# Attention and FFN on eight cores: casting transfers issued one group later, the first held until group 1's own x has landed

## The chip, the cores and the metric

The kernel runs on all eight cores of one Trainium2 chip, one launch, no traffic between the cores. Each core has five engines with instruction streams of their own: TensorE (PE, matmuls; PEld is its loading of weights), VectorE (DVE), ScalarE (ACT), GpSimd (POOL) and SyncE (SP). SP and POOL also issue the DMA transfers: SP's go to queue q1, POOL's to queue q0, and the same 16 DMA engines of the core serve both. The metric is the device time of the slowest core in microseconds. Each time is of one execution, and medians of several are compared.

## The reference

One transformer layer with the norm after each part, on x of 4 sequences x 8192 rows x 1024 columns in float32: causal attention with a single head of 1024 (the projections Wq, Wk, Wv, Wo), a norm, a feed-forward part in low-rank form with GELU, a norm.

```python
q, k, v = x @ Wq, x @ Wk, x @ Wv
scores = where(causal, q @ k.T, -inf)
attn = softmax(scores / sqrt(1024))
x = layernorm(x + (attn @ v) @ Wo)
H = gelu((x @ U1) @ V1 + b1)             # 1024 -> 256 -> 4096
x = layernorm(x + (H @ U2) @ V2 + b2)    # 4096 -> 256 -> 1024
```

## The kernel before

**Tiling.** Two cores share a sequence and take turns at blocks of 128 rows, so each core owns 32 blocks, worked through in NG = 8 groups of four (512 rows). Group g needs the keys and values of 2g + 2 chunks of 512 rows. The weights are multiplied out ahead (m = Wq Wk^T, w = Wv Wo, made by the core itself), so that keys and values are x itself: scores are z x^T with z = x m, and the output is (p x) w.

**Stages of a group**, in PE's order: S(g), the score tiles (L640), with two stages of the previous group's FFN put between its last tiles (L740); the FFN of group g-1 (L717, L725, L765); transposes of the probabilities (L656) and AV(g), probabilities times x (L672); the product with w (L812), to which DVE adds the core's own x in float32 (L1148) and then norms it; z of the next group (L624); transposes of the normed rows (L831). PE writes to a ring of six PSUM banks and two more banks for sums; a bank is written again when DVE or ACT has emptied it.

**x in bf16.** Keys and values come from DRAM in bf16. Two DRAM tensors hold them: `xtb` (16 chunks, transposed, 1 MB each, for scores and z) and `xnb` (8 groups, 2 MB each, for AV). They are made from the float32 inputs `xt` and `xn` by DRAM-to-DRAM transfers that cast, issued by POOL: `cast_xt(c)` (L387, semaphore d_ct[c]) and `cast_xn(g)` (L390, d_cn[g]). Chunks 0 to 3 of `xtb` are made by the core itself.

**POOL's stream** (L430 to L445) runs over the groups. For group 0 it makes the reciprocal roots of the first norm (L418), and then issues the casts of chunks 4 and 5 and of `xnb` 0 to 2. For each of groups 1 to 5 it waits for the last score tile of S(g) (L433), issues the casts of chunks 2g+4 and 2g+5 and of `xnb` g+2, then does `second_norm` of group g-1 (reciprocal roots, and the stores of four output blocks, L427, semaphore d_out) and the roots of the first norm of group g. Groups 6 and 7 issue no casts.

**SP's stream.** Late in group 1 it waits for the last tile of chunk 3's scores (L520) and for chunks 2 and 3 in DRAM (L522), then loads group 1's own x, four transfers of 512 KB (L517, semaphore d_xo, 16 each), into `p_sb`. Then for each of groups 2 to 7 it loads the chunks for the scores (L460) and the values (L466) into a ring of five slots of 1 MB, `x_ring`. Each load first claims its slot, that is, waits until PE has used what was in it (L453); a score load also waits for its chunk's cast (L459). In group 2 a wait for d_out and the load of own x stand between the score loads and the value loads, and waits for `xnb` 0 to 2 (L537, L538) ahead of the value loads; in later groups SP waits for `xnb` g there. DVE waits for d_xo (L1141) before it adds own x.

Of the kernel before, what the change touches and what calls it, by code (L numbers as in the profile page):

```python
# [15 lines left out]
NG = 8  # L16
# [191 lines left out]
def build_program():  # L208
# [25 lines left out]
    with ctx:  # L234
# [67 lines left out]
        d_ms, d_ml, d_xo, d_c1 = S("d_ms"), S("d_ml"), S("d_xo"), S("d_c1")  # L302
# [29 lines left out]
        def cast_done(eng, piece):  # L332
            by, val = CAST[piece]
            eng.wait_ge(cast_by[by], val)
# [37 lines left out]
        def tile_full(eng, key):  # L372

            if key in RING:
                eng.wait_ge(s_full, RING[key] + 1)
                return ps[RING[key] % RB]
            eng.wait_ge(s_acc, ACC[key] + 1)
            return ps[RB + ACC[key] % 2]
# [3 lines left out]
        @blk.gpsimd  # L382
        def _(g):
            g.memset(mhalf[:, :], -0.5)
            g.drain().then_inc(s_const, 1)
            def cast_xt(c):
                g.dma_start(out=xtb.ap()[c], in_=xt_d.ap()[c]).then_inc(d_ct[c], 16)  # L387

            def cast_xn(gg):
                g.dma_start(out=xnb.ap()[gg].rearrange("e k m -> (e k) m"),  # L390
                            in_=xn_d.ap()[gg].rearrange("e k m -> (e k) m")).then_inc(d_cn[gg], 16)

            g.dma_start(out=msk[:, :], in_=msk_d.ap()[:, :]).then_inc(d_const, 16)
            g.dma_start(out=idb[:, :], in_=id_d.ap()[:, :]).then_inc(d_const, 16)
            cast_done(g, VO[11])
            cast_done(g, VO[15])
            for k in range(8):
                g.dma_start(out=u1_sb[:, k * 256:(k + 1) * 256],
                            in_=u1_d.ap()[k * 128:(k + 1) * 128, :]).then_inc(d_u1, 16)
            g.dma_start(out=b1_sb[:, :], in_=b1_d.ap()[:, :]).then_inc(d_v1, 16)  # L400
            for rc in range(2):
                g.dma_start(out=v2_sb[:, rc * 1024:(rc + 1) * 1024],
                            in_=v2_d.ap()[rc * 128:(rc + 1) * 128, :]).then_inc(d_v2, 16)
            g.dma_start(out=b2_sb[:, :], in_=b2_d.ap()[:, :]).then_inc(d_v2, 16)
            cast_done(g, Y[2])
            cast_done(g, Y[3])
            for rc in range(2):
                g.dma_start(out=v1_sb[:, rc * 4096:(rc + 1) * 4096],
                            in_=v1_d.ap()[rc * 128:(rc + 1) * 128, :]).then_inc(d_v1, 16)
            cast_done(g, Y[6])  # L410
            cast_done(g, Y[7])
            for fq in range(4):
                g.dma_start(out=u2_sb[:, fq * 2048:(fq + 1) * 2048].rearrange("p (f r) -> p f r", f=8),
                            in_=u2_d.ap()[fq * 1024:(fq + 1) * 1024, :].rearrange(
                                "(f p) r -> p f r", p=128)).then_inc(d_u2, 16)
            def rstd_of(col, s_mv, s_rs, n):
                g.wait_ge(s_mv, n)
                g.tensor_tensor(rstd[:, col:col + 1], vpe[:, col:col + 1],  # L418
                                mhalf[:, :], ALU.pow).then_inc(s_rs, 1)

            def second_norm(gi):
                for j in range(4):
                    rstd_of(4 + j, s_mv2, s_rs2, 4 * gi + j + 1)
                if gi < NG - 1:
                    for j in range(4):
                        g.wait_ge(s_ln2, 4 * gi + j + 1)
                        g.dma_start(out=out_d.ap()[4 * gi + j],  # L427
                                    in_=x1_of[gi][:, j * 1024:(j + 1) * 1024]).then_inc(d_out, 16)

            for gi in range(NG):  # L430
                if gi > 0:
                    if gi + 2 < NG:
                        tile_full(g, ("s", gi, 2 * gi + 1, 3))  # L433
                        cast_xt(2 * gi + 4)
                        cast_xt(2 * gi + 5)
                        cast_xn(gi + 2)
                    second_norm(gi - 1)
                for j in range(4):
                    rstd_of(j, s_mv1, s_rs1, 4 * gi + j + 1)
                if gi == 0:  # L440
                    cast_xt(4)
                    cast_xt(5)
                    for i in range(3):
                        cast_xn(i)
            second_norm(NG - 1)  # L445

        @blk.sync
# [108 lines left out]
        def _(t):  # L556
# [214 lines left out]
            for g in range(NG):  # L771
# [15 lines left out]
                for c in range(nt):  # L787
                    for j in range(4):
                        emptied(("t", g, c, j))
                    for e in range(2):  # L790
                        values_chunk(g, e, c)
                    if c + 2 < nt:
                        for _, j in later_turns(g, c + 2):
                            turn_tile(g, c + 2, j)
# [169 lines left out]
        def _(v):  # L964
# [116 lines left out]
            for g in range(NG):  # L1081
# [29 lines left out]
                for c in range(2, nt):  # L1111
                    for _, j in later_turns(g, c):
                        if j % 2 == 0:
                            turn_out(g, c, j)
# [120 lines left out]
```

## Time and profile before

| | us |
|---|---|
| median of 3 runs (lowest to highest) | 1667.98 (1667.39 to 1670.4) |
| profiled execution, its own time | 1671.96 |
| its span, slowest core (core 4) | 1670.4 |
| spans of the eight cores | 1658.7 to 1670.4 |
| PE busy | 1560.5 (93%) |
| DVE busy | 695.7 (42%) |
| ACT busy | 608.8 (36%) |
| POOL busy | 90.5 (5%) |
| q1 (SP), share of the DMA engines' time | 36.4%, 190.86 MB |
| q0 (POOL), share of the DMA engines' time | 20.8%, 49.93 MB |

A span runs from the first to the last instruction of a core. The page divides it into 40 equal slices of 41.8 us, and gives the busy share of each in tenths, 9 being 90% or more. The trace has the profiled execution's instructions with their start and length, what each engine waited for, and for each DMA its issue and its landing. Times within the trace count from the start of the span, and a line number is that of the kernel before.

### The profile page before, as it was taken

How to read it: one execution, taken by the hardware profiler on the slowest of the kernel's cores; microseconds unless marked ns; L12 is line 12 of the kernel's file. 1: busy time of each engine (PE TensorE's matmuls, PEld its weight loads, DVE VectorE, ACT ScalarE, POOL GpSimd, SP SyncE). 2: the span in 40 equal slices, each digit the busy share in tenths (PEclk: the TensorE clock that was granted, in tenths of full speed). 3: DMA queues.
4: the chain of work that ended last, by engine and by line, in shares of the span. 5: the costliest groups of instructions: out<-in, count | busy, mean ns of one | idle time of the engine just before them, and what ended most of it. 6: DMA issues, size and time to landing. Idle time of an engine off the chain costs nothing.

```text
span 1670.4 us, 26312 instructions; the slowest of 8 cores (1658.7 to 1670.4 us)
## 1 busy us (share of the span) xinstructions
PE 1560.5 (93%) x8507; PEld 777.4 (47%) x8672; DVE 695.7 (42%) x1410; ACT 608.8 (36%) x1237; POOL 90.5 (5%) x137
## 2 busy tenths in 40 slices
PE   7899990999999999999999999999999999999985
PEld 2455450545444544454444454544554544454432
DVE  2436240644633544533534531635431634633053
ACT  3533610463246215550244620444620244641023
POOL 0111010000100100001000000000000000001000
PEclk9999995999999999999999999999999999999998
DMA  9899999477469643477543949143048244214501
GB/s 288 273 244 177 118 120 195 153 132 144 140 194 133 145 135 126 105 86 217 175 140 116 123 141 288 51 152 138 2 147 269 102 170 152 82 52 173 155 1 51
DMA packets 72047, 242.48 MB, mean 145 GB/s; under 512 B 4960, under 2 KB 10224, under 8 KB 61296
## 3 DMA queue, kind: packets, MB, share of 16 engines
q1 hardware_dynamic: 60320, 190.86, 36.4%
q0 software_dynamic: 11600, 49.93, 20.8%
q8 instruction: 80, 1.31, 0.3%
q14 instruction: 47, 0.39, 0.1%
HBM read 252.40 MB, written 52.43 MB: 182 GB/s over the span
## 4 chain that ended last, share of the span: by engine, by line
PE 91%; another core or an unknown queue 3%; issue 2%; ACT 1%; DVE 1%; SPq 1%; DMA 1%; DVEq 0%; POOL 0%; ACTq 0%; POOLq 0%
PE ps L640 27%; PE ps L672 27%; PE ps L725 7%; PE ps L624 7%; PE ps L717 6%; PE ps L812 6%; PE ps L656 3%; PE ps L614 2%; PE ps L740 2%; PE ps L765 2%; PE ps L831 1%; SPq L485 1%; DMA x_ring<-wkt 1%; PE ps L687 0%
## 5 line engine op out<-in xcount | busy, mean ns | idle before, releaser
L672 PE MATMUL ps<-p_sb,x_ring 128*128 128x512 bf16 (+3 forms) x2247 | 462.9, 361 | 6.8 <-ACT ot L846 3.2
L640 PE MATMUL ps<-x_ring,zt 128*128 128x512 bf16 (+2 forms) x2164 | 444.9, 362 | 4.7 <-ACT zt L846 2.7
L672 PEld LDWEIGHTS ps<-p_sb,x_ring 128*128 128x128 bf16 x2304 | 217.5, 98 | 229.8 <-issue 4.9
L640 PEld LDWEIGHTS ps<-x_ring,zt 128*128 128x128 bf16 x2208 | 210.7, 98 | 230.7 <-issue 3.8
L980 DVE TENSOR_REDUCE nm<-ps 128x1 f32<-128x512 f32 (+3 forms) x288 | 185.8, 647 | 294.4 <-PE ps L640 284.6
L856 ACT ACTIVATE p_sb<-ps,nm 128x512 bf16<-128x512 f32 (+3 forms) x288 | 187.5, 651 | 253.1 <-DVE nm L980 252.7
L872 ACT ACTIVATE zt<-ps,b_sb 128x512 bf16<-128x512 f32 x256 | 169.5, 691 | 40.8 <-PE ps L717 39.3
L812 PE MATMUL ps<-wvo,ot 128*128 128x512 bf16 x500 | 113.4, 384 | 43.5 <-DVE p_sb L1148 42.5
L725 PE MATMUL ps<-zt,wf 128*128 128x512 bf16 x502 | 145.0, 379 | 4.7 <-ACT zt L872 4.2
L717 PE MATMUL ps<-p_sb,wf 128*128 128x512 bf16 x500 | 144.8, 379 | 1.5 <-DVE p_sb L1067 0.9
L1123 DVE CAST ot<-ps 128x512 bf16<-128x512 f32 x32 | 22.1, 692 | 268.0 <-PE ps L672 268.0
L846 ACT ACTIVATE zt<-ps 128x512 bf16<-128x512 f32 x64 | 38.8, 606 | 246.0 <-PE ps L624 246.0
L846 ACT ACTIVATE ot<-ps 128x512 bf16<-128x512 f32 x32 | 19.1, 597 | 287.9 <-PE ps L672 287.9
L931 ACT ACTIVATE p_sb<-ps 128x512 bf16<-128x512 bf16 (+1 forms) x144 | 75.6, 573 | 115.5 <-PE ps L656 115.4
L418 POOL TENSOR_TENSOR rstd<-vpe,mhalf 128x1 f32<-128x1 f32 x64 | 48.7, 761 | 1070.1 <-DVE vpe L1014 1070.1
L624 PE MATMUL ps<-x_ring,p_sb 128*128 128x512 bf16 x437 | 97.2, 379 | 3.8 <-ACT ot L955 1.6
L812 PEld LDWEIGHTS ps<-wvo,ot 128*128 128x128 bf16 x512 | 50.4, 99 | 103.1 <-issue 46.0
L998 DVE COPY p_sb<-ps 128x512 bf16<-128x512 bf16 (+2 forms) x144 | 53.9, 392 | 89.3 <-PE ps L656 88.0
L725 PEld LDWEIGHTS ps<-zt,wf 128*128 128x128 bf16 x512 | 50.0, 98 | 66.4 <-issue 7.4
L717 PEld LDWEIGHTS ps<-p_sb,wf 128*128 128x128 bf16 x512 | 50.0, 98 | 59.1 <-issue 1.6
L991 DVE TENSOR_SCALAR p_sb<-p_sb,fac 128x512 bf16<-128x512 bf16 (+3 forms) x288 | 74.8, 341 | 0.1
L1010 DVE BATCH_NORM_STATS2 bst<-x 128x6 f32<-128x512 f32 x112 | 72.1, 685 | 5.1
(82 smaller groups left out, 961.4 us busy)
## 6 DMA issues: line engine op xcount, KB each, us to landing
x_ring<-xtb SPq DMA_DIRECT2D x67, 1024.0 KB, 5.9
x_ring<-xnb SPq DMA_DIRECT2D x48, 1024.0 KB, 6.8
xnb<-xn POOLq DMA_DIRECT2D x8, 2048.0 KB, 53.8
x<-xo SPq DMA_DIRECT2D x24, 512.0 KB, 9.0
xtb<-xt POOLq DMA_DIRECT2D x12, 1024.0 KB, 26.3
out<-x POOLq DMA_DIRECT2D x24, 512.0 KB, 7.5
x_ring<-xnb SPq DMA_DIRECT2D x16, 768.0 KB, 5.4
wf<-wvt SPq DMA_DIRECT2D x8, 512.0 KB, 18.0
```

The lines of the kernel that those rows point to most:

```text
L624: mm = t.matmul(ps[b][:, :], m_sb[:, ec * 1024 + f * 128:ec * 1024 + (f + 1) * 128], xs[:, off + ec * 512:off + (ec + 1) * 512], start=(ec ...
L640: mm = t.matmul(ps[b][:, 0:w], zt[:, ec * 512 + j * 128:ec * 512 + (j + 1) * 128], xs[:, off + ec * 512:off + ec * 512 + w], start=(ec == ...
L672: mm = t.matmul(ps[b][:, q0:512], ring[:, off + k * step:off + k * step + 128], P[:, p0 + q0:p0 + 512], start=(c == 0 and k == 0), stop=(c ...
L717: mm = t.matmul(ps[b][:, :], v1_sb[:, rc * 4096 + fc * 128:rc * 4096 + (fc + 1) * 128], p1_sb[:, rc * 512:(rc + 1) * 512], start=(rc == 0) ...
L725: mm = t.matmul(ps[b][:, :], u2_sb[:, fc * 256 + rc * 128:fc * 256 + (rc + 1) * 128], h_sb[:, (fc % 8) * 512:(fc % 8 + 1) * 512], start=(f ...
L812: mm = t.matmul(ps[b][:, :], ot[:, e * 512 + j * 128:e * 512 + (j + 1) * 128], wvo[:, e * 1024 + h * 512:e * 1024 + (h + 1) * 512], start= ...
L856: sc.activation(blocks(c, j, w // 128), b[:, 0:w].rearrange("p (n k) -> p n k", k=128), AF.Exp, bias=nm[:, k:k + 1], scale=1.0, accum_out= ...
L872: sc.activation(h_sb[:, (fc % 8) * 512:(fc % 8 + 1) * 512], b[:, :], AF.Gelu_apprx_tanh, bias=b1_sb[:, fc:fc + 1]).then_inc(out_of["gelu"], 1)
L931: sc.activation(blocks(c, j, n), b[:, 0:n * 128].rearrange("p (n k) -> p n k", k=128), AF.Copy).then_inc(out_of["turn_act"], 1)
L980: v.tensor_reduce(nm[:, k:k + 1], src[:, 0:width(g, c, j)], AX.X, ALU.max, negate=True).then_inc(s_nm, 1)
L991: v.tensor_scalar(pv, pv, fac[:, j * 16 + ti:j * 16 + ti + 1], None, ALU.mult).then_inc(s_scaled, 1)
L1010: v.bn_stats(bst[:, j * 12 + h * 6:j * 12 + (h + 1) * 6], half(g, j, h))
```

## The change

POOL's casting transfers move. Group 0 still issues the casts of chunks 4 and 5, but no `xnb` cast. In group 1, POOL no longer waits for the last score tile; it waits until group 1's own x has landed (d_xo at 64, that is four transfers of 16) and issues `xnb` 0 to 2. In groups 2 to 6 it waits for the last score tile of the group, as before, and issues the casts of chunks 2g+2 and 2g+3 and of `xnb` g+1, that is, what the next group reads; before, groups 1 to 5 issued what the group after the next reads. SP's stream and the other engines' are as they were.

```diff
             for gi in range(NG):
                 if gi > 0:
-                    if gi + 2 < NG:
+                    if gi == 1:
+                        g.wait_ge(d_xo, 64)
+                        for i in range(3):
+                            cast_xn(i)
+                    elif gi + 1 < NG:
                         tile_full(g, ("s", gi, 2 * gi + 1, 3))
-                        cast_xt(2 * gi + 4)
-                        cast_xt(2 * gi + 5)
-                        cast_xn(gi + 2)
+                        cast_xt(2 * gi + 2)
+                        cast_xt(2 * gi + 3)
+                        cast_xn(gi + 1)
                     second_norm(gi - 1)
                 for j in range(4):
                     rstd_of(j, s_mv1, s_rs1, 4 * gi + j + 1)
                 if gi == 0:
                     cast_xt(4)
                     cast_xt(5)
-                    for i in range(3):
-                        cast_xn(i)
             second_norm(NG - 1)
```

## Rows read from the trace of the kernel before

**Rows 1.** Page, busy tenths in 40 slices of the span: PE and DMA.
```profile
PE   7899990999999999999999999999999999999985
...
DMA  9899999477469643477543949143048244214501
```
**Rows 2.** Chain that ended last, core 4, 200 to 330: start, length, what.
```profile
240.28 51.04 another core or an unknown queue
```
**Rows 3.** Waits, 200 to 330: who, for whom, us in total, times, longest.
```profile
DVE p_sb L1148 <- DMA p_sb<-xo: 51.2, 1, 51.2
...
PE ps L812 <- DVE p_sb L1148: 42.5, 1, 42.5
```
**Rows 4.** Timeline, SP: start, length, line, what, count (loads issued).
```profile
187.15 2.46 SPq L517 DMA_DIRECT2D p_sb<-xo  x4
189.76 130.51 SPq L460 DMA_DIRECT2D x_ring<-xtb  x6
...
239.61 2.48 SPq L460 DMA_DIRECT2D x_ring<-xtb  x4
...
319.94 0.32 SPq L460 DMA_DIRECT2D x_ring<-xtb  x1
```
**Rows 5.** Own x of group 1 (tile xo, 100 to 300), from issue.
```profile
DMA to landing us min/median/max: 46.8/84.0/102.3
```
**Rows 6.** Own x of group 2 (tile xo, 319 to 325), from issue.
```profile
DMA to landing us min/median/max: 8.2/10.2/11.0
```
**Rows 7.** Timeline, POOL: the casts (L387, L390) and the stores (L427).
```profile
139.72 1.58 POOL L387 DMA_DIRECT2D xtb<-xt  x2
141.28 1.51 POOL L390 DMA_DIRECT2D xnb<-xn  x3
...
181.15 0.51 POOL L390 DMA_DIRECT2D xnb<-xn  x1
...
232.50 1.25 POOL L427 DMA_DIRECT2D out<-x  x2
...
354.29 1.06 POOL L387 DMA_DIRECT2D xtb<-xt  x2 [47.12 <-PE ps L640]
```
**Rows 8.** The four early xnb casts (tile xnb, POOL, 140 to 182), from issue.
```profile
DMA to landing us min/median/max: 63.8/93.3/106.4
```
**Rows 9.** DMA queues, 200 to 260: packets, MB, share of 16 engines.
```profile
q0 software_dynamic: 248, 6.06, 90.8%
q1 hardware_dynamic: 250, 0.94, 7.1%
```
**Rows 10.** Casts of chunks 4 and 5 (tile xtb, POOL, 139 to 142), from issue.
```profile
DMA to landing us min/median/max: 35.9/40.3/44.8
```
**Rows 11.** Timeline, PE, 235 to 320: output product of group 1, first score tile after.
```profile
239.32 10.52 PE L812 MATMUL ps<-wvo,ot 128*128 128x512 bf16 x47
...
314.46 0.22 PE L640 MATMUL ps<-x_ring,zt 128*128 128x128 bf16 x1
```
**Rows 12.** Timeline, PE, 425 to 466: the same stage of group 2.
```profile
428.66 13.98 PE L812 MATMUL ps<-wvo,ot 128*128 128x512 bf16 x62
...
458.75 0.22 PE L640 MATMUL ps<-x_ring,zt 128*128 128x128 bf16 x1
```
**Rows 13.** The xnb casts of groups 2 to 5 (tile xnb, POOL, 300 on).
```profile
DMA to landing us min/median/max: 42.2/43.3/43.7
```
**Rows 14.** The score loads issued from 239.61 (tile xtb, SP), from issue.
```profile
DMA to landing us min/median/max: 59.6/63.3/65.9
```
**Rows 15.** The score load issued at 189.76 (tile xtb, SP), from issue.
```profile
DMA to landing us min/median/max: 105.6/105.6/105.6
```
**Rows 16.** The xtb casts of groups 2 to 5 (tile xtb, POOL, 300 on).
```profile
DMA to landing us min/median/max: 15.6/21.8/27.5
```
**Rows 17.** Core 0: its span, and the hole in its chain of waits.
```profile
core 0: 1660.4 us, clock 0.981
...
237.88 44.76 another core or an unknown queue
```

## The prediction, made before the changed kernel was run

> **What bounds the kernel now.** I read the page first: PE is busy nearly everywhere except in slice 6, where its digit is 0 while the DMA digit is 9 [rows 1]. So there is one hole, and in it the DMA engines are full. The chain of waits gives its size: on the slowest core, core 4, 51.04 us from 240.28 to 291.32 with no engine behind it [rows 2]. The waits of that stretch resolve it: DVE at L1148 (attention product plus own x, group 1) waits 51.2 us for the transfer of own x into `p_sb`, and PE waits 42.5 us for that DVE line, since its six ring banks are full of products that nobody empties [rows 3].
>
> Next: why is own x late? SP issues its four transfers from 187.15 [rows 4]; they take 46.8 to 102.3 us to land [rows 5], so the last one is there at about 291. The same four transfers of group 2, started when no casting transfer runs, land in 8.2 to 11.0 us [rows 6]. What stands in the way is on POOL's queue: casts of chunks 4 and 5 issued from 139.72, three 2 MB `xnb` casts from 141.28, and at the end of S(1) chunks 6 and 7 and a fourth `xnb` cast at 181.15 [rows 7]. The first `xnb` cast lands 63.8 us after its issue, at 205; the last 106.4 us, at 287.5 [rows 8]. From 200 to 260 us q0 (POOL) holds 248 packets, 6.06 MB and 90.8% of the DMA time, q1 (SP) 250 packets, but 0.94 MB and 7.1% [rows 9]. The two queues take turns packet by packet, 24 KB against 4 KB on average: SP gets 0.94 MB in 60 us, 16 GB/s. Own x is 2 MB, and that is the whole stall.
>
> **The change, part by part.** It takes from POOL's stream three `xnb` casts ahead of group 1, and two `xtb` and one `xnb` cast at the end of group 1's scores. It adds a wait of POOL on own x of group 1, behind which the three `xnb` casts go out; the others move one group later (end of S of groups 2 to 6). The bytes are the same.
>
> *Own x.* Up to 185 us nothing changes: chunk 5's cast, issued about 140.8, lands after 44.8 us [rows 10], at 185.6. SP's issue at 187.15 thus meets an empty q0. Bounds: 11.0 us to landing [rows 6] and 102.3 as now [rows 5]. I take 11, since with the casts gone the state is that of group 2: own x is there at about 200, against DVE's need at 240.
>
> *The stage.* PE starts group 1's output product at 239.32 and the scores of group 2 at 314.46: 75.1 us [rows 11]. In group 2 the same stage, with the same loops, runs from 428.66 to 458.75: 30.1 us [rows 12]. The gain of core 4 is 75.1 - 30.1 = **45.0 us**. It is less than the 51.2 us wait because PE had already put 10.5 us of the product into free banks [rows 11]. S(2) then starts at 239.3 + 30.1 = 269.4.
>
> *The wait on POOL.* It ends at about 200. Behind it on POOL stand the held casts, then the reciprocal roots and the output stores of group 0, which go out from 232.50 [rows 7], when AV(1) has let DVE make their input. The wait is covered by some 30 us and costs nothing; if own x came after that, group 0's second norm on DVE would be late too, and the same us are paid once more at most.
>
> *The held casts.* After the wait POOL issues 6 MB. In group 2, 4 MB (two chunks, one `xnb`) are issued from 354.29 [rows 7], the third of them 1 us later, and that lands after 42.2 to 43.7 us [rows 13]: 43 to 45 us in all. Two MB more cost 20.6: between the landings at 205 and 287.5 three `xnb` and two chunks, 8 MB, went through, 10.3 us each [rows 8]. So they end at 200 + 44 + 20.6 = 264 to 265. SP's wait for them sits behind the last score load of group 2, which claims the slot of the first tile of S(2), free 319.94 - 314.46 = 5.5 us into S(2) [rows 4, 11], so at 275. Covered by 10 us, and the values are read only after S(2) and the FFN.
>
> *What now meets them.* The four 1 MB score loads issued at 239.61 [rows 4] share the engines with the held casts until about 264. Now they land 59.6 to 65.9 us after issue [rows 8, 14], so from 299.2 to 307.5, 11.7 to 20 us after the last cast, with the rest of own x and chunk 4 ahead of them. An upper bound for the first is therefore 264.6 + 11.7 = 276, against its need at 275; the others come 2.8 us apart, faster than a tile of S(2) reads them (5.5 us for the first, narrow one). Bounds: 0 and 2 us; I take 0, since at least 1 MB fewer stands ahead. Chunk 4's load is issued at 189.76, right behind own x. Its bounds: now it lands 105.6 us later [rows 15], at 295.4, 4 us after own x, which would be 204; or, if the casts overtake it whole, 1 MB at 16 GB/s [rows 9], 62 us after 200, 262, against z at 239.3 + 14.0 = 253 [rows 12]: 0 and 9 us. I take 0, the queue's own order.
>
> *Casts one group later.* In groups 2 to 6 two chunks and one `xnb` cast go out at the end of S, as in 2 to 5 today, for the next group instead of the one after. Those chunks land 15.6 to 27.5 us after issue [rows 16]. Chunk 2g+2 is first read by z: in group 2 at 428.66 + 13.98 = 442.6 [rows 12], 88 us after the issue at 354.29 [rows 7], less 8 us for the load (as long as a load of own x [rows 6]). Cover 80 us against 15.6, and in later groups AV, which lies between, has more chunks; cost nothing. The new casts in group 6 fall in a stretch like those of 2 to 5.
>
> The Trainium skill speaks against this part ("DMA: Bandwidth & Descriptors", Rules for kernel authors): to overlap a DMA with compute one issues it early and waits for it late. By that rule holding the casts and moving them later can only expose them, and the time would be 1668 or more. No row here supports it: the early issue is what the hole of 51 us goes with.
>
> *Sum.* The profiled execution took 1671.96 us (span 1670.4, core 4), 4 us over the median 1667.98. 1671.96 - 45.0 = 1627.0; from the median, 1667.98 - 45.0 = **1623 us**. No other core takes over: core 0 has a span of 1660.4 and a hole of 44.76 [rows 17], so it gains 6.3 us less than core 4 but starts 10 us lower.
>
> **Rivals.** (1) *The held casts starve S(2).* Casts and score loads still take turns; if the casts lasted as long as now, to 287.5, the first score load would land at 299, 24 us late: 1623 + 24 = 1647. It decides from casts that end after about 266. For it: the 16 GB/s [rows 9]. Against: only 6 MB go out after 200, where 8 MB are still to come now. (2) *Nothing moves.* The change doesn't do what it says: own x is held by something else than the casts, or the wait is replaced at once by another that ends near 290: 1668. For it: chunk 4's load and the four others also land only near 300 [rows 14, 15]. Against: 8.2 to 11.0 us in group 2 [rows 6]. (3) *Slower: casts come too late for the next group.* Place: SP's wait for chunk 2g+2 ahead of its score load, behind which all later loads queue; z waits. A chunk that lands L us after its cast's issue stalls group 2 by L - 80. The gain is gone at L = 125; at L = 140 it is 60 - 45 = 15 us worse than before, 1683. For it: a cast behind others took 106.4 us [rows 8]. Against: 15.6 to 27.5 us at this very place, with nothing ahead in q0 [rows 16].
>
> **How the numbers follow.** Forecast 1623: 0.88. Rival 1 (1627 to 1647): 0.07. Rival 2: 0.03. Rival 3: 0.02. A difference under 0.2% (3.3 us) can't be told from no change in this kernel. Faster 0.95, same 0.03, slower 0.02. Range: below, 6 us for the scatter of executions (1667.4 to 1670.4, and 1671.96 in the profile): 1617; above, the 9 us bound of chunk 4's load: with 1 us of scatter 1633. It holds nearly all of the forecast's 0.88 and the mild end of rival 1.
>
> **What would show it.** Right: slice 6 of PE is 9; L1148 has no wait for own x; own x lands by 205; the `xnb` casts go out at about 200 and have landed by 265; L812 to L640 in group 1 is about 30 us; chunks 6 and 7 are cast at about 309, 45 us before 354. Wrong: if PE at L624 or L640 waits between 253 and 290 for a load (rival 1, or chunk 4's), if L1148 still waits (rival 2), or if z of groups 3 to 7 waits (rival 3).

## The result, and the profile after

The changed kernel takes 1627.2 us, the median of four executions from 1626.8 to 1627.7, against 1669.1 (1667.4 to 1670.4) in the same comparison: ratio 0.975, 95% interval 0.9733 to 0.9767. Two more executions, in which the cores of one die or of both were granted a lower clock, took 1820.8 and 1937.9 us, and one execution each of the first three experiments below and of the last went the same way (1793.7 to 1900.7 us); every time compared here is of an execution without that. Its profiled execution took 1627.65 us, with a span of 1626.1 on the slowest core, now core 0. Line numbers behind POOL's loop are two higher than before: L814 is the output product, L642 the score tiles, L674 AV, L1150 the sum with own x.

The page first, PE, clock and DMA in 40 slices, now of 40.7 us:

```profile
PE   6899999999999999999999999999999999999985
...
PEclk9999999999999999999999999999999999999998
DMA  9899696665465613739146565346457244215401
```

Slice 6 of PE, 0 before [rows 1], is 9. Of the DMA digits, slices 4 and 6 were 9 and are 6. The granted clock of PE has lost its one dip; before, its row was:

```profile
PEclk9999995999999999999999999999999999999998
```

The timeline of PE in group 1's last stage (start, length, line, operation, count):

```profile
241.56 13.98 PE L814 MATMUL ps<-wvo,ot 128*128 128x512 bf16 x62
...
271.65 0.22 PE L642 MATMUL ps<-x_ring,zt 128*128 128x128 bf16 x1
```

The stage takes 30.1 us, as in group 2 before [rows 12], instead of 75.1 [rows 11]. In the waits of 200 to 330 (who, for whom, us in total, times, longest) the two lines that named the hole [rows 3] are gone. What is left of the sum with own x is this one:

```profile
DVE p_sb L1150 <- PE ps L814: 2.0, 2, 1.0
```

DVE now waits for PE's product, and not for own x. Own x itself, from issue to landing, against 46.8 to 102.3 us before [rows 5]:

```profile
DMA to landing us min/median/max: 3.7/5.8/7.7
```

POOL's timeline shows the held casts, released by that landing, and the next casts, released by S(2):

```profile
191.69 1.51 POOL L390 DMA_DIRECT2D xnb<-xn  x3 [47.28 <-DMA p_sb<-xo]
...
311.47 1.06 POOL L387 DMA_DIRECT2D xtb<-xt  x2 [50.97 <-PE ps L642]
```

Three landings from issue, in this order: the three held `xnb` casts; the four score loads of S(2) issued from 241.85; the chunk casts of groups 2 to 6.

```profile
DMA to landing us min/median/max: 23.8/42.8/62.3
...
DMA to landing us min/median/max: 17.5/22.9/27.4
...
DMA to landing us min/median/max: 16.0/22.0/27.1
```

The held casts are done at 192.7 + 62.3 = 255.0; the first score load lands at 259.4, and the last at 271.0, 0.7 us before S(2) begins. The chunk casts land as quickly as those at the end of S did before [rows 16], and no PE wait for a load is left from 200 to 1600.

### The profile page after: what moved, and what is told of

Its sections match the earlier page's. It is cut to its first block, busy times and chain, and to the rows that moved or that the text cites. A ratio compares the mean times of both kernels' runs of the same rounds, so it can differ in the third digit from the quotient of the medians.

```text
span 1626.1 us, 26313 instructions; the slowest of 8 cores (1620.1 to 1626.1 us)
## 1 busy us (share of the span) xinstructions
PE 1558.3 (96%) x8507; PEld 777.4 (48%) x8672; DVE 695.7 (43%) x1410; ACT 608.8 (37%) x1237; POOL 91.2 (6%) x137
## 4 chain that ended last, share of the span: by engine, by line
PE 94%; issue 2%; ACT 1%; DMA 1%; DVE 1%; DVEq 0%; SPq 0%; ACTq 0%
PE ps L674 28%; PE ps L642 28%; PE ps L727 7%; PE ps L626 7%; PE ps L814 7%; PE ps L719 7%; PE ps L658 4%; PE ps L616 2%; PE ps L742 2%; PE ps L767 2%; PE ps L604 1%; PE ps L833 1%; DMA wf<-wkt 1%; PE ps L689 0%; ACT zt L874 0%
## 5 line engine op out<-in xcount | busy, mean ns | idle before, releaser
L674 PE MATMUL ps<-p_sb,x_ring 128*128 128x512 bf16 (+3 forms) x2247 | 462.9, 361 | 6.8 <-ACT ot L848 3.2
L642 PE MATMUL ps<-x_ring,zt 128*128 128x512 bf16 (+2 forms) x2164 | 444.9, 362 | 4.7 <-ACT zt L848 2.7
L674 PEld LDWEIGHTS ps<-p_sb,x_ring 128*128 128x128 bf16 x2304 | 217.5, 98 | 229.8 <-issue 4.9
L642 PEld LDWEIGHTS ps<-x_ring,zt 128*128 128x128 bf16 x2208 | 210.7, 98 | 230.6 <-issue 3.8
L814 PE MATMUL ps<-wvo,ot 128*128 128x512 bf16 x500 | 111.0, 379 | 0.8 <-issue 0.2
L814 PEld LDWEIGHTS ps<-wvo,ot 128*128 128x128 bf16 x512 | 49.8, 98 | 58.6
```

Source lines behind the costliest of these rows:

```text
L642: mm = t.matmul(ps[b][:, 0:w], zt[:, ec * 512 + j * 128:ec * 512 + (j + 1) * 128], xs[:, off + ec * 512:off + ec * 512 + w], start=(ec == ...
L674: mm = t.matmul(ps[b][:, q0:512], ring[:, off + k * step:off + k * step + 128], P[:, p0 + q0:p0 + 512], start=(c == 0 and k == 0), stop=(c ...
L814: mm = t.matmul(ps[b][:, :], ot[:, e * 512 + j * 128:e * 512 + (j + 1) * 128], wvo[:, e * 1024 + h * 512:e * 1024 + (h + 1) * 512], start= ...
```

## The experiments

Each was timed beside the kernel before.

**The wait taken away.** The casts keep their new groups, but the three held ones go out at the end of S(1).

```diff
-                        g.wait_ge(d_xo, 64)
+                        tile_full(g, ("s", 1, 3, 3))
```

> The changed kernel, but POOL waits for the last score tile of S(1) instead of group 1's own x, so that the three xnb casts go out at about 180, ahead of own x (182 to 187). Theory (casts in front of own x make the hole, packet by packet): the casts run from about 185 to 247; until then SP gets 16 GB/s, so some 0.95 MB of own x's 2 MB, the rest at 260 GB/s: it lands at about 252, L1148 waits 10 to 12 us for it. In the kernel before a wait of 51 us cost 45, as PE fills free banks first, so the cost is about 5: 1632 us (1629 to 1637). Rival (fewer casts in group 1 are what helps, the wait is idle): 1627. Rival (the wait is the whole gain): 1668.

Measured: 1629 us, ratio 0.977 (0.9753 to 0.9786), an interval that overlaps the changed kernel's. Landings from issue on the slowest core, core 2: first own x (issued 179.4 to 180.8), then the three casts (179.8 to 180.8); and PE's timeline:

```profile
DMA to landing us min/median/max: 5.4/42.5/69.3
...
DMA to landing us min/median/max: 27.2/46.8/67.6
```

```profile
238.87 10.52 PE L814 MATMUL ps<-wvo,ot 128*128 128x512 bf16 x48
251.15 3.61 PE L814 MATMUL ps<-wvo,ot 128*128 128x512 bf16 x16 [1.75 <-DVE p_sb L1150]
...
272.73 0.22 PE L642 MATMUL ps<-x_ring,zt 128*128 128x128 bf16 x1
```

As the theory has it, own x is stuck until the casts end (248.4) and lands 1.7 us later, at 250.1. But that is only some 10 us after DVE wants it, and PE fills free banks until 249.4: the hole is 1.75 us, the stage 33.9 us against 30.1. On cores 0, 4 and 6 the stage takes 33.0 to 33.6 us; on the four odd cores DVE waits some 4 us for own x, PE not at all, and the stage takes 30.1. So the wait alone is worth 3 to 4 us on half of the cores and nothing on the others. Most of the gain is in place without it, since 6 MB instead of 10 MB of casts stand in group 1's way.

**The hold alone.** The order of the kernel before, except that `xnb` 0 to 2 go out behind the wait on own x, with chunks 6, 7 and `xnb` 3 right behind.

```diff
-                        tile_full(g, ("s", gi, 2 * gi + 1, 3))
+                        if gi == 1:
+                            g.wait_ge(d_xo, 64)
+                            for i in range(3):
+                                cast_xn(i)
+                        else:
+                            tile_full(g, ("s", gi, 2 * gi + 1, 3))
                         cast_xt(2 * gi + 4)
...
                     cast_xt(5)
-                    for i in range(3):
-                        cast_xn(i)
```

> The kernel before with the three xnb casts held until own x has landed, but the casts of chunks 6 and 7 and of xnb 3 right behind them, and the later ones two groups ahead as in the kernel before. Theory: own x lands by 195 and L1148 doesn't wait; 10 MB of casts run without a pause from about 195 to 300 (10.3 us per MB). The four score loads issued at about 240 take turns with them, 8 KB against 32 KB, 26 GB/s: the first lands at about 281 (needed 275 to 277), the second only when the casts end, at about 302 (needed 281). Stall in S(2) some 22 us: 1650 us (1640 to 1655). Rival (the hold alone brings the gain): 1627. Rival (score loads get a fair share of bytes beside casts): 1627 to 1630.

Measured: 1648 us, ratio 0.9881 (0.9865 to 0.9898). PE's waits from 200 to 330; the landings of the four score loads issued from 238.80; and the queues from 245 to 290 (packets, MB, share of 16 engines):

```profile
PE ps L643 <- DMA x_ring<-xtb: 19.5, 2, 18.2
```

```profile
DMA to landing us min/median/max: 36.2/60.7/66.4
```

```profile
q0 software_dynamic: 192, 4.72, 89.0%
q1 hardware_dynamic: 192, 1.44, 13.3%
```

Own x lands in at most 10.3 us, and the stall has moved to S(2), 19.5 us where some 22 were expected. The last two rows are the mechanism: 192 packets of one queue, 192 of the other, while the bytes stand at 3.3 to 1. The first load needs 36.2 us for 1 MB, the others come only when the casts have ended at 295.3.

**Small cast packets.** The kernel before with its casts in the old order, each cut into rows.

```diff
-                g.dma_start(out=xtb.ap()[c], in_=xt_d.ap()[c]).then_inc(d_ct[c], 16)
+                g.dma_start(out=xtb.ap()[c].rearrange("(s p) f -> p s f", p=16),
+                            in_=xt_d.ap()[c].rearrange("(s p) f -> p s f", p=16)).then_inc(d_ct[c], 16)
...
-                g.dma_start(out=xnb.ap()[gg].rearrange("e k m -> (e k) m"),
-                            in_=xn_d.ap()[gg].rearrange("e k m -> (e k) m")).then_inc(d_cn[gg], 16)
+                g.dma_start(out=xnb.ap()[gg].rearrange("e (s p) m -> p (e s) m", p=16),
+                            in_=xn_d.ap()[gg].rearrange("e (s p) m -> p (e s) m", p=16)).then_inc(d_cn[gg], 16)
```

> The kernel before, order of the casts untouched, but each cast's access pattern is cut so that a packet is one row (2 KB written for xnb, 8 KB for xtb, instead of 32 KB). Theory (turns per packet): own x's 32 packets of 4 KB per engine meet 32 packets of 2 KB, so it lands some 20 to 25 us after its issue, by about 212, and L1148 doesn't wait: 1627 us, up to 1632 if the score loads meet xtb packets. Rival (shares go by bytes or by queue, whatever the packet): own x lands at about 290 as before, 1668.

Measured: 1633 to 1645 us in three executions, ratio 0.982 (0.9785 to 0.9854). Own x, issued from 178.93, and the queues from 185 to 205:

```profile
DMA to landing us min/median/max: 13.4/18.7/22.5
```

```profile
q0 software_dynamic: 659, 1.32, 57.6%
q1 hardware_dynamic: 614, 2.49, 42.7%
```

No cast was moved and no wait added, and own x lands in 22.5 us, by 205.4, with 1.9 times the bytes of the casts beside it. So the turns went by packets, and not by bytes. On six of the eight cores the span is 1622.2 to 1624.8 us, as in the changed kernel. The remaining 6 us of the profiled execution lie on the other two cores, and in another place: the output stores of group 0 stand behind all of the casts on q0 and land only 64 us after issue; SP waits 27.4 us for them, its value loads come late, meet the next casts, and AV(2) waits. The execution of 1645 us has no trace, and its further 11 us stay open. SP's waits, 200 to 330, and PE's, 200 to 420:

```profile
SPq L534 <- DMA out<-x: 27.4, 1, 27.4
```

```profile
PE ps L673 <- DMA x_ring<-xnb: 6.3, 1, 6.3
```

**Large packets of own x.** The other side of the same turn: own x in DRAM as rows of 16 KB. (In this kernel the core's own rows in chunks 2 and 3 are group 0's instead of group 1's, so what it computes is not the layer; the work is the same.)

```diff
-    xo_d = nc.dram_tensor("xo", [32, 128, 1024], F32, kind="ExternalInput")
+    xo_d = nc.dram_tensor("xo", [8, 128, 4096], F32, kind="ExternalInput")
...
-                for j in range(4):
-                    s.dma_start(out=dst[:, j * 1024:(j + 1) * 1024],
-                                in_=xo_d.ap()[4 * g + j]).then_inc(d_xo, 16)
+                s.dma_start(out=dst[:, :], in_=xo_d.ap()[g]).then_inc(d_xo, 16)
...
-                    v.wait_ge(d_xo, 64 * g)
+                    v.wait_ge(d_xo, 16 * g)
...
```

> The kernel before, order of the casts untouched, but own x lies in DRAM as one row of 16 KB per partition and group and is loaded by one DMA, so that its packets are 16 KB instead of 4 KB. Theory (turns per packet): own x of group 1 is 8 packets per engine, each behind one cast packet of about 4.3 us: it lands some 35 us after its issue, at about 222, before DVE needs it at 240. Then the same turns hit the chunks: chunk 4 (8 packets) lands at about 257 (needed 253), the next at about 288 when the casts end (needed 279), so 10 to 20 us of stall show at z and S(2) instead: 1642 us (1635 to 1650). Rival (shares by bytes or queue): own x lands at about 290, 1668.

Measured: 1647 us, ratio 0.988 (0.9865 to 0.9895). Own x from issue (190.51); the queues from 200 to 230; PE's waits from 200 to 330:

```profile
DMA to landing us min/median/max: 50.3/50.3/50.3
```

```profile
q0 software_dynamic: 99, 2.72, 78.0%
q1 hardware_dynamic: 97, 1.59, 20.6%
```

```profile
PE ps L622 <- DMA x_ring<-xtb: 20.0, 1, 20.0
```

Again packet for packet, 99 to 97, but SP now gets 1.59 MB in 30 us, 53 GB/s, against the 16 GB/s of [rows 9]. Own x lands at 240.8, in time; the hole opens at the next load in the queue, chunk 4's, which z needs. From issue to landing it took 15 us longer than expected: 50.3 us over 8 packets is 6.3 us a turn, where I had counted 4.3 for the cast packet alone. The 16 KB packet's own part is 1.0 us (an estimate: 20.6% of 16 times 30 us, over 97 packets). And in the first 9.5 us, from 190.5 to 200, the turns were not even, with 40 packets of q0 to 18 of q1. What is left of the 15 us stays open.

**Later casts.** The changed kernel with the casts of groups 2 to 6 behind the output stores, in AV: the third rival of the prediction, made real.

```diff
-                    elif gi + 1 < NG:
-                        tile_full(g, ("s", gi, 2 * gi + 1, 3))
+                    second_norm(gi - 1)
+                    if gi > 1 and gi + 1 < NG:
                         cast_xt(2 * gi + 2)
                         cast_xt(2 * gi + 3)
                         cast_xn(gi + 1)
-                    second_norm(gi - 1)
```

> The changed kernel, but in groups 2 to 6 the casts go out behind the output stores of the previous group (in AV) instead of at the end of S: in group 2 at about 380 instead of 311. Theory: chunk 6's cast lands 16 us later, at 396, against z at 400; its load then takes turns with the casts of chunk 7 and of xnb 3, 8 packets per engine behind one cast packet of 4.9 us each, until the casts end at about 423: it lands at about 425, so z of group 3 waits some 25 us. In group 3 the same (casts 540 to 583, load in at 585, z at 573) costs 12, in group 4 some 4, later nothing, as AV grows: 1627 + 41 = 1668 us (1658 to 1672). Rival (only the landing of the cast counts, 396 + 8 against 400): 1632. Rival (lateness is hidden by the ring's loads ahead): 1627.

Measured: 1763.6 us, ratio 1.0575 (1.0559 to 1.059), far beyond what was expected. PE's waits over the whole span; and the queues from 795 to 820, in AV(4):

```profile
PE ps L673 <- DMA x_ring<-xnb: 85.0, 5, 26.6
PE ps L625 <- DMA x_ring<-xtb: 42.6, 2, 27.4
```

```profile
q0 software_dynamic: 115, 2.72, 95.5%
q1 hardware_dynamic: 117, 0.23, 4.7%
```

The second line is what the theory foresaw: z of groups 3 and 4 waits 27.4 and 15.2 us for its chunk, against 25 and 12. The first it had missed: from group 4 on AV loads values while it runs, in packets of 2 KB, and beside the casts they get 0.23 MB in 25 us, 9 GB/s. Together the two lines are 127.6 of the 136 us by which this kernel is slower than the changed one.

**A longer hold.** The changed kernel with the three held casts behind the output stores of group 0, at about 237 instead of 191.

```diff
-                    if gi == 1:
-                        g.wait_ge(d_xo, 64)
-                        for i in range(3):
-                            cast_xn(i)
-                    elif gi + 1 < NG:
+                    if gi > 1 and gi + 1 < NG:
...
                     second_norm(gi - 1)
+                    if gi == 1:
+                        g.wait_ge(d_xo, 64)
+                        for i in range(3):
+                            cast_xn(i)
```

> The changed kernel, but the three held xnb casts go out behind the output stores of group 0 (about 239) instead of when own x has landed (about 191). Theory: they run from about 243 to 305. The four score loads issued at about 241 have the engines to themselves for a few us, so the first lands in time (about 247); the others get 8 KB a turn: the second at about 286 (needed 281), the third when the casts end, at about 306 (needed 288). S(2) stalls some 17 us: 1644 us (1637 to 1650); own x and L1148 as in the changed kernel. Rival (any time after own x will do): 1627.

Measured: 1656 us, ratio 0.9928 (0.9908 to 0.9948). PE's waits from 200 to 330, and the four score loads issued from 238.79:

```profile
PE ps L642 <- DMA x_ring<-xtb: 25.5, 2, 15.2
```

```profile
DMA to landing us min/median/max: 45.1/68.4/73.2
```

The direction is right, the size was not: the first load did not slip in ahead. The stores were still running (the last landed at 244.4) and the casts followed at once, so it landed at 283.9 and S(2) waited 10 us for it, and then 15.2 for the second. Holding the casts longer only moves them in front of the next urgent load.

## Why the prediction was right

**What bounds the kernel, and why.** The hole was the wait for own x, and it is gone. That turns go by packets was read from [rows 9]; the second to fifth experiments each show it, with loads in packets of 8, 4, 16 and 2 KB, by counts that are equal or, with small cast packets, within 7%, while both queues have work. The one exception seen is the start of own x in 16 KB packets, above.

**The stage: 45.0.** It shrank to 30.1 us, as taken from group 2. The 45.0 were read from two timelines and are right, but the reason that I gave for their being less than 51.2 is not: less 10.5 that would be 40.7. PE itself waits 42.5 us [rows 3], from 249.84 to 292.38. The other 2.5 us are clock, which the prediction does not mention: after this standstill the rest of the product ran at a granted clock of 0.50, the level of 1.2 GHz, where the part ahead of it and z behind it had 1.00, 2.4 GHz. It took 5.8 us, up to z; group 2's product takes 13.8 up to z (428.66 to 442.47), so after its first 10.5 it has 3.3 left. From the kernel before (stretch, length, PE busy and instructions, granted clock, DMA share, GB/s):

```profile
core 4: us, PE busy (x), PEclk, DMA share, GB/s
239.32:249.84 10.52, 10.47 (x49) 1.00 1.01 121
292.38:297.00 4.62, 4.40 (x10) 0.50 0.98 293
298.19:306.00 7.81, 7.81 (x38) 1.00 0.32 125
```

Core 4 went from a span of 1670.4 to 1623.2; over the eight cores the mean span fell from 1665.8 to 1623.9, 41.9 us. Core 0, which I had below core 4 (1622 against 1625), ended the slowest at 1626.1, because its output product began at 241.56, 4.6 us later than in the profiled execution before (236.92 on that core). That skew comes from ahead of the stage and no run explains it.

**Own x, held casts, score loads.** Own x: 7.7 us against the 11 taken. The wait on POOL ended at 191, not 200, since SP's issue came earlier on this core (182). The casts then took 63.3 us from the first issue, against 64.6. The first score load came 4.4 us after the last cast, within the bound of 11.7, and nearly 18 us ahead of its need (5.5 us into S(2), at 277). Chunk 4's load landed right behind own x, so its 9 us bound stayed empty. The terms put at nothing did cost nothing.

**What was off** is small and is the last step of the sum: the number. I took 45.0 us off the median, 1667.98, and forecast 1623; off the profiled execution, which had the hole of 51 us, it gives 1627.0, and 1626.8 to 1627.7 were measured. The 45.0 are those of one of the cores with a long hole. In that execution the stage lasted 67.8 to 69.7 us on cores 0, 2 and 3 and 74.7 to 77.7 on the others, 73.1 on average, so shrinking it to 30.1 gives 43 us a core; the product began 1 us later on average after the change, which leaves 42, and the spans fell by 41.9. The stage is also what made the cores differ: their spans lie 11.7 us apart, and without the stage 4.4 (1590.9 to 1595.3). So an execution 4 us faster probably had shorter holes on its slowest cores, and then the same gain isn't there to take. From cores to executions this is inferred, as only one execution before has a trace.

**What the prediction left open** is which part of the change does it. I put the whole stall down to the casts ahead of own x and had the wait clear them. The runs show two parts that largely overlap: the later groups without the wait give 38 us of the 42, the wait without the later groups 19. With six MB of casts in the way own x is late by no more than PE's free banks cover; with ten it is late by the whole hole, and if own x passes first, the same ten starve S(2) instead. That is rival 1. The second experiment took 1648 us against 1647 in its price, but that the two agree is partly luck: the casts lasted to 295.3 and not 287.5, and S(2) waited 1.3 us for the first load, where 24 were priced, and 18.2 for the second.

**Rival 3** is real as a place, and its price was too low. I had counted SP's wait for the cast as all of it, with 80 us of cover. In group 2 the casts went out at 375.7 instead of 311.5, and the kernel lost 136 us, because the transfers that share the engines with them starve well before the cast's own landing is late. The rule to issue a DMA early and wait for it late (the Trainium skill, "DMA: Bandwidth & Descriptors", Rules for kernel authors) agrees with that run, 1763.6 us against 1627.2, and not with the change itself, where the later issue is faster by 2.5%.

## What to carry to other kernels

When a transfer is late, look first at what else the 16 engines were doing and at the size of the two queues' packets: in all of these runs the one with the smaller packets got the smaller share, whatever its urgency. A bulk transfer without a hurry is best placed where no small-packet load is in flight, and "as early as possible" is a bad place when a short, urgent load follows; a wait of the bulk's issuer on the urgent landing cost nothing here, where POOL had no other work until 227. After moving it, check the next load that it meets.

## What the hardware showed that I had not expected

- Cutting only the packets of a cast, with no change of order, brought own x from up to 102.3 us [rows 5] to 22.5. The casts paid 9 us for it in all, the last landing at 296.6 instead of 287.5 [rows 8]: the second and third `xnb` cast landed 24.2 and 18.4 us after the one ahead, against 20 before, and the fourth 26.5 us after chunk 7, against 21.5.
- Stores on POOL's queue go behind casts issued earlier on it: 64 us with the small packets, 30 us in the changed kernel, for 512 KB that land in 3.1 to 8.4 us ahead of the casts in the last experiment.
- Value loads in 2 KB packets fall to 9 GB/s beside the casts, a little over half of what own x got in 4 KB packets [rows 9].
- After a standstill PE works on at half of the clock for a while: granted 0.50 in the 4.6 us that follow the wait of 42.5 us in the kernel before, and 0.54 in the 5.2 us that follow a wait of 10.2 us in the last experiment. Such a stall costs a little more than its wait.
